# The shared expert of the attention stage in three fp32r passes of high and low parts

## Chip, cores and metric

The kernel runs on one core of a Trainium2 chip. The metric is the device time of one execution in microseconds; lower is better. The profile is of one execution on that core.

## What is computed

`x` is (16, 512, 256): 16 graphs of 512 nodes with 256 features, and `adj` holds a 512 x 512 weighted adjacency for each. Four blocks follow one another, each adding to `x`: a three-layer graph convolution, a mixture of 8 experts (top 2), a graph attention of 8 heads, and a mixture of 64 experts (top 2) with a shared expert. The change is in the last block's shared expert:

```
xf = layernorm(x).reshape(-1, 256)
...
shared = jax.nn.silu(xf @ sw1) * (xf @ sw3) @ sw2     # sw1, sw3: 256 x 256, sw2: 256 x 256
return (shared + routed).reshape(bs, slen, d)
```

The attention block, beside whose work the shared expert runs, is for each graph and head

```
attn = jnp.tanh(A[:, None] * jnp.einsum('bhnj,bhmj->bhnm', Xc, Xp))
Xh = jnp.einsum('bhnm,bhmk->bhnk', attn, Xp)
...
return jax.nn.relu(out)
```

## The kernel before

Five phases run one after another: `gcn_phase`, `moe0_phase`, `attention_phase`, `moe1_phase`, `combine_phase`. The names of their tiles begin with a_, b_, c_, d_ and e_ in the profile. The change is in `attention_phase` alone (c_, from about 1042 to 1948 us).

That phase is a pipeline over the 16 graphs, written out by hand for each engine: a queue of instructions for TensorE (`pe`), ScalarE (`act`), VectorE (`dve`), GpSimd (`pool`) and SyncE (`sp`), tied by semaphores. `pairs` runs the first and last two graphs straight and the others in a loop, two graphs a turn. Each engine works in order: an instruction that waits holds up all behind it.

One graph `b` is eight units `u` (two groups of four heads, four blocks of 128 nodes), each in two halves `c` (two heads each). For each half, TensorE makes scores (`scores`, L1294, three fp32r products into `p_s`), VectorE multiplies them by the adjacency (`products`, L1755), ScalarE applies tanh (`tanhs`, L1564), and TensorE multiplies by the projected values (`values`, L1307, into `p_o`). Scores of unit `u+1` are issued as soon as the product of unit `u` has freed the same half of `p_s`; `values` of unit `u-1` follow in the first half. VectorE's product of a unit also waits until `values` of two units before have read the `att` buffer.

The rest of the work is fitted between the halves. TensorE has `side_a(u)` after the first half's scores and before `values`, and `side_b(u)` after the second half's scores. ScalarE has a side after each tanh. VectorE has one `side(u)` after the two products of a unit. Three graphs are in flight: in the turn of graph `b` the sides project graph `b+1` (`turn`, `wide` with `wp`, `project_c`, `turn_back`), and for graph `b-1` they add the attention output (`add_attention`), normalise (`stats3`, `apply3`), transpose (`turn` of `xn3`), route (`logits`, `exps`, `scores_of`, `best_of`, `members_of`) and do the first part of the shared expert: `wide` with `ws1` and `ws3`, `silus`, `gate_shared`. For graph `b-2` they finish it: the second `gate_shared`, `count_before`, `places_of`, then `down` (the product with `ws2`, L1345) and `add_shared`. `late` marks turns that have a graph `b-2`, graphs 2 to 15.

The places that matter below, in TensorE's order:

- unit 0: `count_before`, `values(7)` of the graph before, then `down(0)` in `side_b`
- unit 1: `turn_back` of `ot`, `values`, then `down(1)` in `side_b`
- unit 5, second half: `wide(ws1, 0)`; unit 6, first half: `wide(ws3, 0)`; unit 7: `wide(ws1, 1)` in the first half, `wide(ws3, 1)` in the second

and in VectorE's:

- unit 0: `gate_shared(b-2, 1)`, `places_of`, `stats1`
- unit 1: `add_shared(b-2, 0)`, `add_attention`, `stats3`, `apply1`
- unit 2: `add_shared(b-2, 1)`, `apply3`
- unit 4: one `split_projection`; unit 5: `add_attention`, `split_c`, `split_projection`, `scores_of`
- unit 6: `gate_shared(b-1, 0)`, `best_of`; unit 7: `members_of`, `split_c`

`p_w` has three banks that all side products share. `exact` (L117 to 121) multiplies in three fp32r passes: high by high, high by low, low by high; `low_part` (L125) makes a low part by subtracting the high part, which a ScalarE copy to fp32r has made. The scores, `project_c` and the routed experts use it already. `wide` and `down` multiply plain fp32; the compiler makes two instructions of each such product, so a `wide` is four in the profile and a `down` eight.

Of the kernel before, what the change touches and what calls it, by code (L numbers as in the profile page):

```python
# [1070 lines left out]
def attention_phase(nc, a, m, sb):  # L1071
# [3 lines left out]
    with ExitStack() as ctx:  # L1075
# [10 lines left out]
        cd = sb(ctx, "c_cd", [P, GRP, P])  # L1086
# [11 lines left out]
        xt3 = sb(ctx, "c_xt3", [P, KD, N])  # L1098
        st1, mv1, rs1 = sb(ctx, "c_st1", [P, T, 6]), sb(ctx, "c_mv1", [P, T, 2]), sb(ctx, "c_rs1", [P, T])
# [39 lines left out]
        cd_split = sem("cd_split")  # L1139
# [11 lines left out]
        R1, R2 = 6, 11  # L1151
# [7 lines left out]
        def _(sp):  # L1159
# [11 lines left out]
            for dst, name in ((wp[:], "wp"), (bpc[:], "bpc"), (wg[:], "wg"), (ws1[:], "ws1"),  # L1171
                              (ws3[:], "ws3"), (ws2[:], "ws2")):
                sp.dma_start(dst, a[name]).then_inc(s_w, 16)
# [112 lines left out]
        def _(pe):  # L1286
# [83 lines left out]
            def graph(q, h, first, last):  # L1370
# [6 lines left out]
                def side_a(u):  # L1377
                    if u == 0 and late:
                        pe.wait_ge(member_ready, b - 1)
                        pe.wait_ge(sh_ready, KHS * (b - 2) + 2)  # L1380
                        count_before(pe, m, count, member, count_done)
                    if u == 1 and post:
# [5 lines left out]
                        turn_back(ot[:, 1], 2, back_done)  # L1388
# [18 lines left out]
                    if u == 4 and not last:  # L1407
                        pe.wait_ge(xpt_ready, GRP * (b + 1) + 1)
                        if post:
                            pe.wait_ge(xt3_ready, KD * b)  # L1410
                        turn_back(xpf[:, 0], 2, xp_done)
                    if u == 5:
# [3 lines left out]
                        turn_back(ot[:, 0], z, back_done)  # L1416
                    if u == 6 and post:
                        pe.wait_ge(x3_ready, GRP * b + 1)
                        wide(ws3, 0, xt3, z, up_done)
                    if u == 7 and post:  # L1420
                        if not last:
                            pe.wait_ge(xp_ready, GRP * (b + 1) + 2)
                        wide(ws1, 1, xt3, 2, up_done)

                def side_b(u):
                    if u == 0 and late:
                        pe.wait_ge(hs_ready, KHS * (b - 1))
                        pe.wait_ge(xct_lo, GRP * b + GRP)
                        down(0, z)
# [11 lines left out]
                    if u == 3 and not last:  # L1441
                        if post:
                            pe.wait_ge(xt3_ready, KD * (b - 1) + 1)
                        wide(wp, 1, xt, z, xpt_done)
                    if u == 4 and post:
                        pe.wait_ge(xt3_ready, KD * b)
# [7 lines left out]
                    if u == 5 and post:  # L1454
                        pe.wait_ge(sg_ready, b)
                        wide(ws1, 0, xt3, w, up_done)
# [3 lines left out]
                    if u == 6 and not last:  # L1460
                        pe.wait_ge(xpt_lo, GRP * (b + 1) + 2)
                        if post:
                            pe.wait_ge(sh_ready, KHS * (b - 1) + 1)
                        project_c(1 - h, 1, w)
                    if u == 7 and post:
                        pe.wait_ge(hs_ready, KHS * (b - 1) + 1)
                        wide(ws3, 1, xt3, z, up_done)
# [21 lines left out]
            pe.wait_ge(cd_split, 2)  # L1489
# [5 lines left out]
            pe.wait_ge(sh_ready, KHS * (B - 1))  # L1495
# [3 lines left out]
            turn_back(ot[:, 1], 2, back_done)  # L1499
            pe.wait_ge(hs_ready, KHS * (B - 1))  # L1500
# [6 lines left out]
            pe.wait_ge(xt3_ready, KD * B)  # L1507
            pe.wait_ge(x4_ready, TB * (B - 1))
            logits(1)
            wide(ws1, 0, xt3, 0, up_done)  # L1510
            wide(ws3, 0, xt3, 2, up_done)
            pe.wait_ge(sg_ready, B)
            wide(ws1, 1, xt3, 1, up_done)
            pe.wait_ge(sh_ready, KHS * (B - 1) + 1)
            wide(ws3, 1, xt3, 0, up_done)
            pe.wait_ge(hs_ready, KHS * (B - 1) + 1)
            pe.wait_ge(member_ready, B)
            count_before(pe, m, count, member, count_done)
            pe.wait_ge(hs_ready, KHS * B)
# [4 lines left out]
        def _(act):  # L1524
            act.wait_ge(s_w, 16 * NL)
            act.wait_ge(init, 4)
            act.activation(cdh[:], cd[:], ACT.Copy).then_inc(cd_split, 1)
# [614 lines left out]
```

## Time and profile before

| | |
|---|---|
| median of 3 runs | 2394.15 us (2393.25 to 2413.09) |
| profiled execution by itself | 2397.83 us |
| its span, first to last instruction | 2396.0 us |
| mean granted TensorE clock | 0.934 |
| TensorE busy | 2066.4 us (86%) |
| TensorE weight loads | 1519.6 us (63%) |
| VectorE busy | 1587.7 us (66%) |
| ScalarE busy | 1215.9 us (51%) |
| GpSimd busy | 1070.8 us (45%) |

The shares are averages over five phases. In 40 slices of the span, the attention stage is slices 18 to 32: TensorE's busy tenths are 9 or 8 nearly throughout, VectorE's 7. The granted clock is a mean over a stretch of full speed (2.4 GHz, 1.00) and half speed (1.2 GHz, 0.50). A TensorE instruction's duration includes time in which the next is already under way, so its cost in a stream is read from start to start.

### The profile page before, as it was taken

The numbers are of one execution on the slowest core, as the hardware profiler recorded it, in microseconds if no ns is written. First come the engines' busy times: TensorE is split into PE (matmuls) and PEld (weight loads), VectorE is DVE, ScalarE is ACT, GpSimd is POOL, SyncE is SP. The second block draws the span as 40 slices with busy tenths as digits, with TensorE's granted clock in tenths as the row PEclk, the third lists the DMA queues.
The fourth block names the chain that finished last, engine by engine and source line by source line (L and its number), as shares of the span: only waits on it lengthen the run. The fifth ranks groups of instructions, "written<-read, shape, count | busy, mean of one in ns | idle before, by whom it ended". The sixth has DMA issues, their size and how long they took to land. (4 is left out here: it accounts for less than half of the span.)

```text
span 2396.0 us, 40158 instructions
## 1 busy us (share of the span) xinstructions
PE 2066.4 (86%) x12272; PEld 1519.6 (63%) x12272; DVE 1587.7 (66%) x3412; ACT 1215.9 (51%) x1745; POOL 1070.8 (45%) x1233
## 2 busy tenths in 40 slices
PE   5999999917999999948999999999999859999940
PEld 4999998816888888833444444444444448888830
DVE  5777777624666666626677777777677747766747
ACT  3444444305666666625555555555555427777730
POOL 2355555532333333344245544444552137777750
PEclk9999999958999999978999999989998979999975
DMA  6344444124555555423122121111121025655549
GB/s 268 134 160 164 164 164 173 46 107 157 180 179 184 175 177 177 150 92 106 53 75 70 60 104 60 53 55 54 56 72 39 3 82 185 192 169 185 189 130 353
DMA packets 160812, 311.14 MB, mean 130 GB/s; under 512 B 37164, under 2 KB 100753, under 8 KB 156656
## 3 DMA queue, kind: packets, MB, share of 16 engines
q1 hardware_dynamic: 128688, 268.01, 33.1%
q0 software_dynamic: 32064, 42.40, 5.2%
q8 instruction: 30, 0.49, 0.1%
q14 instruction: 30, 0.25, 0.0%
HBM read 203.93 MB, written 152.12 MB: 149 GB/s over the span
## 5 line engine op out<-in xcount | busy, mean ns | idle before, releaser
L1564 ACT ACTIVATE c_att<-c_att 128x1024 f32<-128x1024 f32 x256 | 270.8, 1058 | 286.9 <-DVE c_att L1755 284.3
L1755 DVE TENSOR_TENSOR c_att<-c_p_s,adj 128x1024 f32<-128x1024 f32 x256 | 300.1, 1212 | 102.8 <-PE c_p_o L1307 93.1
L868 POOL DMA_INDIRECT moe_y<-b_y,b_goal x156 | 166.2, 1066 | 356.5 <-DVE b_y L950 318.8
L1998 POOL DMA_INDIRECT moe_y<-d_y,d_goal x256 | 257.5, 1006 | 116.2 <-issue 53.5
L1294 PEld LDWEIGHTS c_p_s<-c_xcth,c_xpth 32*128 32x128 f32 x512 | 48.5, 187 | 248.2 <-DVE c_att L1755 125.0
L119 PE MATMUL b_p_y<-b_w2h,b_hh 128*128 128x256 f32 x624 | 182.1, 292 | 7.0 <-DVE b_hl L125 5.8
L1294 PE MATMUL c_p_s<-c_xcth,c_xpth 32*128 32x512 f32 x512 | 131.3, 510 | 64.1 <-DVE c_att L1755 62.8
L125 DVE TENSOR_TENSOR b_hl<-b_ht,b_hh 128x512 fp32r<-128x512 f32 x156 | 108.0, 693 | 100.6 <-ACT b_ht L1064 100.6
L120 PE MATMUL b_p_y<-b_w2l,b_hh 128*128 128x256 f32 x624 | 174.5, 280 | 0.0
L121 PE MATMUL b_p_y<-b_w2h,b_hl 128*128 128x256 f32 x624 | 174.4, 280 | 0.0
L335 POOL DMA_INDIRECT moe_in<-a_xn,a_rows x128 | 141.6, 1106 | 57.5 <-issue 29.2
L1255 POOL DMA_INDIRECT moe_in<-c_xn,c_rows x128 | 129.1, 1009 | 53.8 <-issue 39.5
L1307 PE MATMUL c_p_o<-c_att,c_xp 128*32 128x512 f32 x1024 | 148.6, 655 | 0.0
L125 DVE TENSOR_TENSOR d_xl<-d_p_tr,d_xh 128x1024 fp32r<-128x1024 f32 x64 | 78.4, 1225 | 89.3 <-ACT d_xh L1959 89.3
L1326 PE MATMUL c_p_w<-c_xt,c_ws 128*128 128x512 f32 x256 | 132.8, 646 | 1.6 <-DVE c_att L1755 1.6
L152 POOL TENSOR_SCALAR c_rs<-c_mv 128x4 f32<-128x4 f32 x32 | 7.7, 241 | 275.6 <-DVE c_mv L145 275.6
L119 PE MATMUL b_p_h<-b_xh,b_w1h 128*128 128x512 f32 x312 | 124.3, 398 | 3.6 <-DVE b_w1l L125 3.6
L119 PEld LDWEIGHTS b_p_y<-b_w2h,b_hh 128*128 128x128 f32 x624 | 117.6, 189 | 15.1 <-DVE b_hl L125 15.1
L121 PE MATMUL b_p_h<-b_xh,b_w1l 128*128 128x512 f32 x312 | 124.0, 398 | 0.0
L120 PE MATMUL b_p_h<-b_xl,b_w1h 128*128 128x512 f32 x312 | 124.0, 397 | 0.0
L1215 POOL TENSOR_SCALAR c_g<-c_g,c_ggate 128x256 f32<-128x256 f32 x128 | 117.8, 932 | 9.8 <-DMA c_g<-moe_y 6.8
L1063 ACT ACTIVATE b_hh<-b_p_h,b_b 128x512 fp32r<-128x512 f32 x156 | 107.5, 689 | 27.9 <-PE b_p_h L121 12.7
(235 smaller groups left out, 6035.8 us busy)
## 6 DMA issues: line engine op xcount, KB each, us to landing
b_w<-in_moe_w SPq DMA_DIRECT2D x78, 512.0 KB, 4.8
moe_in<-a_zeros SPq DMA_DIRECT2D x65, 520.0 KB, 11.4
d_xin<-moe_in SPq DMA_DIRECT2D x64, 520.0 KB, 3.5
adj<-in_adj SPq DMA_DIRECT2D x32, 1024.0 KB, 7.2
b_xin<-moe_in SPq DMA_DIRECT2D x39, 520.0 KB, 6.2
c_g<-moe_y SPq DMA_DIRECT2D x32, 512.0 KB, 4.7
moe_y<-c_zeros SPq DMA_DIRECT2D x32, 512.0 KB, 7.0
d_w<-in_moe_w SPq DMA_DIRECT2D x64, 256.0 KB
```

Source lines behind the costliest of these rows:

```text
L119: pe.matmul(out, lh, rh, start=start, stop=False)
L120: pe.matmul(out, lh, rl, start=False, stop=False)
L121: return pe.matmul(out, ll, rh, start=False, stop=stop)
L125: return dve.tensor_tensor(low, whole, high.bitcast(F32), ALU.subtract)
L335: pool.indirect_dma_start(out=m["moe0_in"], out_offset=bass.IndirectOffsetOnAxis(ap=rows[:, h, k, t:t + 1], axis=0), in_=xn2[:, h, t, :], ...
L868: pool.indirect_dma_start(out=m["moe0_y"], out_offset=bass.IndirectOffsetOnAxis(ap=goal[:, h, t:t + 1], axis=0), in_=y[:, h, t, :], in_off ...
L1294: mm = pe.matmul(p_s[:, i, :], left[r, s, tok], right[r, f, :], start=(n == 0), stop=(n == 2))
L1307: mm = pe.matmul(p_o[DH * i:DH * i + DH, :], xp[:, par, t, col:col + DH], att[:, u % 2, i, :], start=(t == 0), stop=(t == T - 1))
L1326: mm = pe.matmul(p_w[:, bank, :], w[:, k, f * P:(f + 1) * P], src[:, k, :], start=(k == 0), stop=(k == KD - 1))
L1564: act.activation(part, part, ACT.Tanh).then_inc(att_ready, 1)
L1755: dve.tensor_tensor(att[:, u % 2, 2 * c:2 * c + 2, :], p_s[:, 2 * c:2 * c + 2, :], adj[:, h, u % T, :].unsqueeze(1).broadcast_to([P, 2, N] ...
L1998: pool.indirect_dma_start(out=m["moe1_y"], out_offset=bass.IndirectOffsetOnAxis(ap=goal[:, h, t:t + 1], axis=0), in_=y[:, h, t, :], in_off ...
```

## The change

The shared expert's four up products (`wide` with `ws1`, `ws3`) become `up`, and `down` calls `exact`: three fp32r passes each. For that, the three weights are split once (copies on ScalarE, low parts on VectorE, in unit 1 of graph 0), the transposed normed input is split for each graph (`evac_turned3` makes two copies in place of one, `split_turned` the low part), and each of the two chunks of the gated hidden values is split (`shared_high` on ScalarE, `split_shared` on VectorE). TensorE's `down(0)` moves from the second half of unit 0 to the first half of unit 1, behind `turn_back`. To make room in memory, `ot` has one buffer for two, with a wait of `evac_values` for `back_done`, and the weights as loaded, and `cd`, lie in the buffer `xn3` that is used later. Semaphore counts follow.

```diff
-        ws1, ws3 = sb(ctx, "c_ws1", [P, KD, HS]), sb(ctx, "c_ws3", [P, KD, HS])
-        ws2 = sb(ctx, "c_ws2", [P, KHS, D])
+        ws1 = sb(ctx, "c_ws1h", [P, KD, HS], F32R), sb(ctx, "c_ws1l", [P, KD, HS], F32R)
...
+        xt3h, xt3l = sb(ctx, "c_xt3h", [P, KD, N], F32R), sb(ctx, "c_xt3l", [P, KD, N], F32R)
...
-        ot = sb(ctx, "c_ot", [P, GRP, N])
+        ot = sb(ctx, "c_ot", [P, N])
+        shh, shl = sb(ctx, "c_shh", [P, KHS, N], F32R), sb(ctx, "c_shl", [P, KHS, N], F32R)
         sh = sb(ctx, "c_sh", [P, KHS, N])
+        cd = xn3[:, 1, 2:2 + GRP, 0:P]
+        raw = (xn3[:, 0, 0:2, 0:D], xn3[:, 0, 2:4, 0:D], xn3[:, 1, 0:2, 0:D])
...
+            def up(w, c, dst):
+                col = slice(c * P, (c + 1) * P)
+                for k in range(KD):
+                    mm = exact(pe, dst, (w[0][:, k, col], w[1][:, k, col]), (xt3h[:, k, :], xt3l[:, k, :]),
+                               k == 0, k == KD - 1)
+                mm.then_inc(up_done, 1)
...
             def down(c, bank):
                 for t in (2 * c, 2 * c + 1):
+                    tok = slice(t * P, (t + 1) * P)
                     for i in range(KHS):
-                        mm = pe.matmul(by_pair(bank)[:, t % 2, :], sh[:, i, t * P:(t + 1) * P], ws2[:, i, :],
-                                       start=(i == 0), stop=(i == KHS - 1))
+                        mm = exact(pe, by_pair(bank)[:, t % 2, :], (shh[:, i, tok], shl[:, i, tok]),
+                                   (ws2[0][:, i, :], ws2[1][:, i, :]), i == 0, i == KHS - 1)
                 mm.then_inc(down_done, 1)
...
-                        turn_back(ot[:, 1], 2, back_done)
+                        turn_back(ot, 2, back_done)
+                    if u == 1 and late:
+                        pe.wait_ge(hs_ready, SH * (b - 1))
+                        pe.wait_ge(xct_lo, GRP * b + GRP)
+                        down(0, z)
...
-                        wide(ws3, 0, xt3, z, up_done)
+                        up(ws3, 0, p_w[:, z, :])
...
-                        wide(ws1, 1, xt3, 2, up_done)
+                        up(ws1, 1, p_w[:, 2, :])
...
-                    if u == 0 and late:
-                        pe.wait_ge(hs_ready, KHS * (b - 1))
-                        pe.wait_ge(xct_lo, GRP * b + GRP)
-                        down(0, z)
...
+            def evac_turned3(b, k, bank):
+                act.wait_ge(tr3_done, KD * b + k + 1)
+                act.activation(xt3h[:, k, :], p_w[:, bank, :], ACT.Copy)
+                act.activation(xt3[:, k, :], p_w[:, bank, :], ACT.Copy).then_inc(xt3_ready, 1)
+
+            def shared_high(b, c):
+                act.wait_ge(hs_ready, SH * b + 2 * c + 1)
+                act.activation(shh[:, c, :], sh[:, c, :], ACT.Copy).then_inc(sh_ready, 1)
+
+            def split_shared_weights():
+                act.wait_ge(s_w, 16 * NL)
+                for dst, src in zip((ws1[0], ws3[0], ws2[0]), raw):
+                    act.activation(dst[:], src, ACT.Copy).then_inc(w_split, 1)
...
                 act.wait_ge(av_done, UNITS * b + T * f + T)
-                act.activation(ot[:, f, :], p_o[:], ACT.Relu).then_inc(ot_ready, 1)
+                if not (is_at(b, 0) and f == 0):
+                    act.wait_ge(back_done, GRP * b + f)
+                act.activation(ot[:], p_o[:], ACT.Relu).then_inc(ot_ready, 1)
...
+                    if u == 7 and post:
+                        shared_high(b - 1, 0)
 
                 def side_b(u):
+                    if u == 0 and post and not is_at(b, 1):
+                        shared_high(b - 2, 1)
...
+            def split_turned(b):
+                dve.wait_ge(xt3_ready, X3 * b + KD)
+                low_part(dve, xt3l[:], xt3[:], xt3h[:]).then_inc(xt3_ready, 1)
+
+            def split_shared(b, c):
+                dve.wait_ge(sh_ready, SH * b + 2 * c + 2)
+                low_part(dve, shl[:, c, :], sh[:, c, :], shh[:, c, :]).then_inc(hs_ready, 1)
+
+            def split_shared_weights():
+                dve.wait_ge(w_split, 5)
+                for w, src in zip((ws1, ws3, ws2), raw):
+                    low_part(dve, w[1][:], src, w[0][:]).then_inc(w_split, 1)
...
                         if not last:
                             stats1(b + 1)
+                        if late:
+                            split_shared(b - 2, 1)
                     if u == 1:
+                        if is_at(b, 0):
+                            split_shared_weights()
                         if late:
                             add_shared(b - 2, 0, z)
...
+                    if u == 4 and post:
+                        split_turned(b - 1)
...
+                        if post:
+                            split_shared(b - 1, 0)
...
             stats3(B - 1)
+            split_shared(B - 2, 1)
             add_shared(B - 2, 0, 0)
...
+            split_turned(B - 1)
             scores_of(B - 1)
             gate_shared(B - 1, 0, 2)
             best_of(B - 1)
+            split_shared(B - 1, 0)
             members_of(B - 1)
             gate_shared(B - 1, 1, 0)
             places_of(B - 1)
+            split_shared(B - 1, 1)
             own_places_of(B - 1)
```

## Rows read from the trace of the kernel before

**Rows 1.** The windows view, 13 graphs together, then two graphs alone

```profile
1168.70:1847.98 679.28, 628.00 (x3367) 302.82 (x3367) 505.93 (x1080) 363.61 (x456) 305.84 (x399) 0.96 0.19 63
...
1322.06:1372.16 50.10, 46.24 (x259) 22.60 (x259) 38.91 (x84) 27.90 (x36) 24.36 (x33) 1.00 0.20 70
1372.16:1424.15 51.99, 47.86 (x259) 23.31 (x260) 38.87 (x84) 28.01 (x36) 24.49 (x33) 0.97 0.19 64
```

**Rows 2.** The view of waits on TensorE, the same 13 graphs

```profile
PE c_p_s L1294 <- DVE c_att L1755: 50.0, 40, 2.1
```

**Rows 3.** The timeline of TensorE, units 7, 0, 1 of one clean graph

```profile
1329.83 1.98 PE L1326 MATMUL c_p_w<-c_xt,c_ws 128*128 128x512 f32 x4
1331.74 1.06 PE L1307 MATMUL c_p_o<-c_att,c_xp 128*32 128x512 f32 x8
...
1335.56 0.50 PE L1294 MATMUL c_p_s<-c_xcth,c_xpth 32*128 32x512 f32 x2
...
1338.86 2.00 PE L1345 MATMUL c_p_w<-c_ws,c_sh 128*128 128x256 f32 x8
1340.96 0.50 PE L1294 MATMUL c_p_s<-c_xcth,c_xpth 32*128 32x512 f32 x2
...
1341.87 0.66 PE L1320 MATMUL c_p_w<-consts,c_ot 128*128 128x128 f32 x4
1342.45 1.06 PE L1307 MATMUL c_p_o<-c_att,c_xp 128*32 128x512 f32 x8
...
1347.94 0.50 PE L1294 MATMUL c_p_s<-c_xcth,c_xpth 32*128 32x512 f32 x2 [1.61 <-DVE c_att L1755]
```

**Rows 4.** The timeline of VectorE, the same stretch

```profile
1332.98 2.36 DVE L1755 TENSOR_TENSOR c_att<-c_p_s,adj 128x1024 f32<-128x1024 f32 x2 [1.03 <-PE c_p_o L1307]
...
1339.72 2.32 DVE L1755 TENSOR_TENSOR c_att<-c_p_s,adj 128x1024 f32<-128x1024 f32 x2
1341.96 0.68 DVE L1676 TENSOR_TENSOR x<-x,c_p_w 128x512 f32 x1
...
1346.67 2.35 DVE L1755 TENSOR_TENSOR c_att<-c_p_s,adj 128x1024 f32<-128x1024 f32 x2
```

**Rows 5.** The timeline of TensorE, one `exact`, then two products of 256 columns

```profile
1364.57 0.48 PE L119 MATMUL c_p_w<-c_xpth,c_cdh 128*128 128x512 f32 x1
1364.89 0.39 PE L120 MATMUL c_p_w<-c_xptl,c_cdh 128*128 128x512 f32 x1
1365.12 0.40 PE L121 MATMUL c_p_w<-c_xpth,c_cdl 128*128 128x512 f32 x1
1365.44 0.51 PE L1294 MATMUL c_p_s<-c_xcth,c_xpth 32*128 32x512 f32 x2
...
2099.97 0.28 PE L120 MATMUL d_p_y<-d_wl,d_hh 128*128 128x256 f32 x1
2100.09 0.28 PE L121 MATMUL d_p_y<-d_wh,d_hl 128*128 128x256 f32 x1
```

**Rows 6.** The timeline of VectorE, units 4 and 5 of another graph

```profile
1519.32 2.36 DVE L1755 TENSOR_TENSOR c_att<-c_p_s,adj 128x1024 f32<-128x1024 f32 x2 [2.33 <-PE c_p_o L1307]
...
1524.98 0.68 DVE L125 TENSOR_TENSOR c_xctl<-c_p_w,c_xcth 128x512 fp32r<-128x512 f32 x1
1525.58 0.68 DVE L125 TENSOR_TENSOR c_xptl<-c_xpf,c_xpth 128x512 fp32r<-128x512 f32 x1
```

**Rows 7.** The groups of instructions, an evacuation (ScalarE) and a low part (VectorE)

```profile
L1531 ACT ACTIVATE c_xt<-c_p_w 128x512 f32<-128x512 f32 x56 | 31.6, 596 | 59.7 <-PE c_p_w L1314 59.6
...
L125 DVE TENSOR_TENSOR d_xl<-d_p_tr,d_xh 128x1024 fp32r<-128x1024 f32 x64 | 78.4, 1225 | 89.3 <-ACT d_xh L1959 89.3
```

**Rows 8.** The windows view, TensorE after three waits; PEclk is the granted clock

```profile
1139.88:1150.33 10.45, 10.45 (x32) 0.51 0.01 2
...
1347.94:1353.94 6.00, 6.00 (x34) 1.00 0.00 0
1398.28:1404.28 6.00, 6.00 (x30) 0.72 0.00 0
```

More of the change, by code:

```diff
@@ L1150, in attention_phase @@
         NL = 6 + HEADS
[L1151 removed]
+        R1, R2, X3, SH = 6, 11, KD + 1, 2 * KHS
         def is_at(b, n):
@@ L1170, in _ @@
             load_g(0)
-            for dst, name in ((wp[:], "wp"), (bpc[:], "bpc"), (wg[:], "wg"), (ws1[:], "ws1"),
-                              (ws3[:], "ws3"), (ws2[:], "ws2")):
+            for dst, name in ((wp[:], "wp"), (bpc[:], "bpc"), (wg[:], "wg"), (raw[0], "ws1"),
+                              (raw[1], "ws3"), (raw[2], "ws2")):
                 sp.dma_start(dst, a[name]).then_inc(s_w, 16)
@@ L1415, in side_a @@
                             pe.wait_ge(xpt_ready, GRP * (b + 1) + 2)
-                        turn_back(ot[:, 0], z, back_done)
+                        turn_back(ot, z, back_done)
                     if u == 6 and post:
                         pe.wait_ge(x3_ready, GRP * b + 1)
-                        wide(ws3, 0, xt3, z, up_done)
+                        up(ws3, 0, p_w[:, z, :])
                     if u == 7 and post:
@@ L1455, in side_b @@
                         pe.wait_ge(sg_ready, b)
-                        wide(ws1, 0, xt3, w, up_done)
+                        if at_one:
+                            pe.wait_ge(w_split, 8)
+                        pe.wait_ge(xt3_ready, X3 * b)
+                        up(ws1, 0, p_w[:, w, :])
                     if u == 5 and not last:
@@ L1462, in side_b @@
                         if post:
-                            pe.wait_ge(sh_ready, KHS * (b - 1) + 1)
+                            pe.wait_ge(sh_ready, SH * (b - 1) + 1)
                         project_c(1 - h, 1, w)
                     if u == 7 and post:
-                        pe.wait_ge(hs_ready, KHS * (b - 1) + 1)
-                        wide(ws3, 1, xt3, z, up_done)
+                        pe.wait_ge(hs_ready, SH * (b - 1) + 1)
+                        up(ws3, 1, p_w[:, z, :])
                 for u in range(UNITS):
@@ L1488, in _ @@
             pe.wait_ge(init, 4)
-            pe.wait_ge(cd_split, 2)
+            pe.wait_ge(w_split, 2)
             project_first()
@@ L1498, in _ @@
             pe.wait_ge(r2_step, R2 * (B - 2) + 2)
-            turn_back(ot[:, 1], 2, back_done)
-            pe.wait_ge(hs_ready, KHS * (B - 1))
+            turn_back(ot, 2, back_done)
+            pe.wait_ge(hs_ready, SH * (B - 1))
             down(0, 0)
@@ L1506, in _ @@
             turn(xn3[:, 1], 1, 2, tr3_done)
-            pe.wait_ge(xt3_ready, KD * B)
+            pe.wait_ge(xt3_ready, X3 * (B - 1) + KD)
             pe.wait_ge(x4_ready, TB * (B - 1))
             logits(1)
-            wide(ws1, 0, xt3, 0, up_done)
-            wide(ws3, 0, xt3, 2, up_done)
+            pe.wait_ge(xt3_ready, X3 * B)
+            up(ws1, 0, p_w[:, 0, :])
+            up(ws3, 0, p_w[:, 2, :])
             pe.wait_ge(sg_ready, B)
[L1513 to L1516, printed above, removed]
+            up(ws1, 1, p_w[:, 1, :])
+            pe.wait_ge(sh_ready, SH * (B - 1) + 1)
+            up(ws3, 1, p_w[:, 0, :])
+            pe.wait_ge(hs_ready, SH * (B - 1) + 1)
             pe.wait_ge(member_ready, B)
             count_before(pe, m, count, member, count_done)
-            pe.wait_ge(hs_ready, KHS * B)
+            pe.wait_ge(hs_ready, SH * B)
             down(0, 1)
@@ L1575, in side_a @@
                     if u == 3 and post:
-                        evac_turned(xt3, 0, z, tr3_done, xt3_ready, b - 1)
-                        evac_turned(xt3, 1, 2, tr3_done, xt3_ready, b - 1)
+                        evac_turned3(b - 1, 0, z)
+                        evac_turned3(b - 1, 1, 2)
                     if u == 4 and not last:
@@ L1589, in side_a @@
                         evac_c(b + 1, 1, w)
+                    if u == 7 and post:
+                        shared_high(b - 1, 0)
                 def side_b(u):
+                    if u == 0 and post and not is_at(b, 1):
+                        shared_high(b - 2, 1)
                     if u == 0 and post:
                         evac_values(b - 1, 1)
+                    if u == 1 and is_at(b, 0):
+                        split_shared_weights()
                     if u == 3 and not last:
@@ L1617, in _ @@
             pairs(act, B, graph)
+            shared_high(B - 2, 1)
             evac_values(B - 1, 1)
-            evac_turned(xt3, 0, 0, tr3_done, xt3_ready, B - 1)
-            evac_turned(xt3, 1, 2, tr3_done, xt3_ready, B - 1)
+            evac_turned3(B - 1, 0, 0)
+            evac_turned3(B - 1, 1, 2)
             exps(B - 1, 1)
             silus(B - 1, 0, 0)
+            shared_high(B - 1, 0)
             silus(B - 1, 1, 1)
+            shared_high(B - 1, 1)
         @block.vector
         def _(dve):
-            dve.memset(cd[:], 0.0).then_inc(init, 1)
+            dve.memset(cd, 0.0).then_inc(init, 1)
             dve.memset(member[:], 0.0).then_inc(init, 1)
             dve.wait_ge(s_w, 16 * NL)
-            dve.wait_ge(cd_split, 1)
-            low_part(dve, cdl[:], cd[:], cdh[:]).then_inc(cd_split, 1)
+            dve.wait_ge(w_split, 1)
+            low_part(dve, cdl[:], cd, cdh[:]).then_inc(w_split, 1)
             def stats1(b):
```

20 lines of the change are left out of this document (11 added, 9 removed).

## The prediction

> **What bounds the kernel now.** First the chain of waits: it holds only the closing combine stage and says nothing of the attention stage, so I went to the windows view, graph by graph. In the attention stage one graph is one turn of the pipeline. Over 13 graphs (1168.70 to 1847.98 us) TensorE is busy 628.0 of 679.3 us, VectorE 505.9, ScalarE 363.6 [rows 1]; that is 52.25 us a graph, 48.3 of it TensorE. This looks like a TensorE bound with 3.9 us of gaps. The view of waits says whose the gaps are: 50.0 us in 40 places, three in each graph, and all of them are `scores` waiting for a product that VectorE has yet to make [rows 2]. So the stage changes hands: where a unit's `side` on VectorE is long, VectorE sets the pace, else TensorE.
>
> The timelines of one clean graph show the places. TensorE waits before units 6 and 7, and 1.61 us before unit 2 (1347.94) [rows 3]. Around units 0 and 1 the two engines are level: TensorE ends `down(0)` about when VectorE ends the first product of unit 1, so `scores` at 1340.96 starts almost at once, and VectorE goes without a pause from 1339.72 over both products, `add_shared` at 1341.96 and the norms to the next products at 1346.67 [rows 3, 4]. Any delay of VectorE between 1337 and 1347 delays the graph.
>
> Third is the clock. A graph with granted clock 1.00 takes 50.10 us, one with 0.97 takes 51.99 [rows 1]. TensorE drops from 2.4 to 1.2 GHz after some of its waits.
>
> **The change part by part.**
>
> **Passes.** A plain fp32 `wide` takes 1.91 us from its start to the next instruction's (1329.83 to 1331.74) [rows 3]. Of `exact`, three products of 512 columns take 0.87 us from start to start, two neighbours being 0.23 apart, so a call costs about 0.17 us on top; at 256 columns neighbours are 0.12 apart [rows 5]. `up` is six of the former: 6 x 0.23 + 0.17 = 1.57, a saving of 0.34 each, four in a graph. `down` is twelve of the latter: 12 x 0.118 + 0.17 = 1.58, for 2.00 as the duration of the old one [rows 3], some 0.33 saved, two in a graph. TensorE does 2.0 us less in a graph. It is worth that only where TensorE sets the pace.
>
> **Units 5 and 6.** `up` of `ws1` chunk 0 and `ws3` chunk 0 end earlier, and TensorE then waits longer: the next product hangs on VectorE, in unit 5 on `add_attention`, two splits and `scores_of`, in unit 6 on the silu and `best_of`. Worth nothing; the gaps before units 6 and 7 grow by 0.34.
>
> **Unit 7.** Here VectorE has slack: its products at 1332.98 stood idle 1.03 us until `values` was done [rows 4]. `up(ws1, 1)` lets `values` end 0.34 earlier; `split_shared(0)` takes 0.60 of the slack (the step between two such passes, 1524.98 to 1525.58 [rows 6]), which 1.03 - 0.34 = 0.69 just covers. Both `up`s count: the next graph starts 0.68 us earlier. If that cover were gone, each 0.1 us over it would cost 0.1 a graph.
>
> **Units 0 and 1.** I count from the start of `scores` at 1335.56. Before, VectorE begins the products of unit 1 at 4.16 (1339.72), TensorE's `scores` follow at 5.40 (1340.96), VectorE's `add_shared` at 6.40, its products of unit 2 at 11.11 (1346.67), TensorE at 12.38 (1347.94) [rows 3, 4]. Now `split_shared(1)` stands behind `stats1` in VectorE's queue: 0.60 more, products at 4.76, `scores` at 4.76 + 1.24 = 6.00. `down(0)` is moved out of the gap that TensorE has after 3.30 (1338.86) to behind `scores` of unit 1 and `turn_back`: it starts at 6.00 + 0.91 + 0.58 = 7.49 and ends at 9.07. VectorE is in order: `add_shared(0)` heads `side(1)` and waits for it, from 7.0 to 9.17, with `add_attention`, `stats3`, `apply1` and the products of unit 2 queued behind. Those took 4.71 from `add_shared` to the products, so 13.88, and TensorE restarts at 15.15 in place of 12.38. Cost: 2.77 us in each of the graphs 2 to 15, 14 of them, 38.8 us. TensorE's two gaps there become 2.7 (from 3.30 to 6.00) and 2.6 us. VectorE's product of unit 2 is late next; nothing hides this.
>
> **Other additions.** `split_turned` (1.2 us, 1024 columns [rows 7]) sits in unit 4, after which VectorE has stood idle 2.33 us before the next products, for TensorE's `values` [rows 6]; free, at most 1.2 a graph without that. ScalarE takes four more copies a graph of about 0.6 us [rows 7]. It is busy 363.6 of 679.3 us [rows 1]. Two of the copies come ahead of a tanh and the projection's evacuation, which `turn_back` in unit 4 awaits; the tanh itself is asked for only by `values` a unit later. Free; without the cover up to 1.2 a graph. The wait of `evac_values` for `back_done` holds up ScalarE's later tanhs if it binds, but the `turn_back` that it names is half a graph old. The shared buffers move no DMA to another place.
>
> **Once only.** In graph 0 VectorE waits in unit 1 for the three weight copies on ScalarE (behind two tanhs, then 3 x 0.6) and subtracts thrice (3 x 0.6): about 4 us. At the end, `split_shared` and the later `down`s (2 x 1.58) come before `add_shared`, and `apply3`, the last graph's routing and its scatters follow; with `evac_turned3` and the last two splits against faster `up`s, about 5 us, 3 to 8.
>
> **The clock.** No row shows a gap of 2.7 us in unit 1, so this is bounded by the nearest restarts. Of 13 restarts into unit 2 read over their first 6 us, three stand at 1.00 and ten below; seven of the ten at 0.72, which is 6.0 x 0.28 = 1.7 us lost [rows 8]. The three had waited 1.6 us (the one shown 1.61 [rows 3]); all seven restarts after 1.77 us or more were low. The worst, after 3.36 us, ran 10.45 us at 0.51: 5.1 lost [rows 8]. The new gap before unit 1 thus loses between 0 and 3.1 us (all of the 3.07 from `scores` to the end of `down(0)` at half clock); I take 1.7. Before unit 2, nine of the twelve restarts from 1244 us on lose it already, so three in twelve are new: 0.4. Together 14 x 2.1 = 29.4. For the longer gaps of units 6 and 7 I add nothing, 0 to 0.9 a graph.
>
> The Trainium skill ("TensorE: Matmul & The Clock Gate", section "Why this matters for your kernels") counts only waits longer than any forecast here as a danger for the clock; by it the 29.4 would be 0. The trace disagrees: the fall came after waits of 1.77 to 2.07 us too.
>
> **Sum.** 38.8 - 15 x 0.68 = 28.6 for the pipeline, 9 once, 29.4 for the clock: 67 us. The profiled execution took 2397.83 us by itself (span 2396.0), so 2464.8; it lies 3.7 above the median, so 2461.
>
> **The rivals.** (1) The longer gaps cost no clock beyond today's: 2397.8 + 37.6 - 3.7 = 2432. For it: three restarts after 1.6 us stayed at 1.00. Against it: none after 1.77 or more did. (2) The low stretches grow, as after 3.36 us (5.1 - 1.7 = 3.4 us more, at every second of the new gaps: 1.7), and units 6 and 7 fall too (0.5): 2.2 us more in 14 graphs, 2492. (3) Faster: TensorE sets the pace and the 2.0 us come through in 15 graphs, 2394 - 30 = 2364. The mechanism is that `down(0)`, in its new place, is finished before VectorE reaches `add_shared`; it decides from the point where VectorE arrives later than 9.1 on the count above. It arrives at 7.0, and the 1.61 us that TensorE already waits for that side speak against it [rows 3]. (4) Gain and loss cancel: the wait for `down(0)` costs half of what I say and no clock; within 1%. (5) Three passes are no cheaper than plain fp32: `project_c` contradicts that [rows 5], and it would add only 0.68 x 15 = 10 us, inside the range.
>
> **How the numbers follow.** Forecast 0.55, with a range of its own of 2440 to 2485; rival 1 0.22, rival 2 0.10, rival 3 0.05, rival 4 0.08. The range runs from 2422 (rival 1 with the once-only costs near nothing) to 2490, leaving out rivals 3 and 4 and part of 2. Runs of this kernel spread by about 1% (2393.25 to 2413.09), so 1% is what counts as a change: faster 0.05, same 0.08, slower 0.87.
>
> **What would show it.** In the changed profile: `up` at 1.57 and `down` at 1.58 from start to start; VectorE's `add_shared` waiting some 2 us for `down` in every graph from 2 on; two TensorE gaps of 2.6 to 2.7 us before units 1 and 2; a granted clock below the 0.96 of now [rows 1] with low stretches in unit 1; a graph of 54 to 56 us in place of 52.25. I am wrong if VectorE's `add_shared` finds `down(0)` done, or if the clock stays at its level through the new gaps.

## The result: 1.038 times as long, inside the range, with one term that the forecast did not have

The changed kernel takes 2488.48 us (median of 4 runs, 2480.31 to 2500.0), the kernel before beside it 2393.7: a ratio of 1.038, interval 1.0313 to 1.0448. The forecast was 2461, its range 2422 to 2490. The profiled execution took 2480.31 us with a span of 2478.4, so 82.4 more than the span of before, where 67 had been forecast. It was the fastest of the four; between the medians it is 94.8.

The windows view of the profile after, the same 13 graphs as in [rows 1], then one graph like the clean one there, then the graph behind it (stretch, length, busy us of PE, PEld, DVE, ACT, POOL, granted clock, DMA share, GB/s):

```profile
1172.01:1925.93 753.92, 639.76 (x3576) 346.94 (x3576) 537.50 (x1119) 387.05 (x508) 311.21 (x399) 0.90 0.17 57
1345.59:1400.70 55.11, 47.21 (x276) 26.23 (x277) 41.46 (x87) 29.75 (x40) 24.74 (x33) 0.94 0.19 63
1400.70:1464.25 63.55, 51.92 (x276) 27.71 (x277) 41.43 (x87) 29.74 (x40) 25.09 (x33) 0.84 0.15 53
```

The 13 graphs take 74.6 us more than in [rows 1], 58.0 each. A good graph takes 55.1 where the good one of before took 50.1, and every second graph in the middle of the stage takes 60 to 63. The granted clock is 0.90 for 0.96. The head of the stage adds 3.3 us (1172.01 against 1168.70), what follows the 13 graphs the remaining 4.5.

The view of waits on TensorE for these graphs, where before had 50.0 us in 40 places, none over 2.1 [rows 2]:

```profile
PE c_p_s L1298 <- DVE c_att L1809: 115.3, 55, 5.6
```

The timeline of TensorE in the good graph, units 7 to 2, which answers to [rows 3]:

```profile
1353.37 0.50 PE L119 MATMUL c_p_w<-c_xt3h,c_ws1h 128*128 128x512 f32 x1
...
1354.97 1.07 PE L1311 MATMUL c_p_o<-c_att,c_xp 128*32 128x512 f32 x8
...
1358.45 0.50 PE L1298 MATMUL c_p_s<-c_xcth,c_xpth 32*128 32x512 f32 x2
...
1364.46 0.49 PE L1298 MATMUL c_p_s<-c_xcth,c_xpth 32*128 32x512 f32 x2 [2.64 <-DVE c_att L1809]
...
1366.41 0.56 PE L119 MATMUL c_p_w<-c_ws2h,c_shh 128*128 128x256 f32 x1
...
1368.88 1.07 PE L1311 MATMUL c_p_o<-c_att,c_xp 128*32 128x512 f32 x8
...
1374.85 0.52 PE L1298 MATMUL c_p_s<-c_xcth,c_xpth 32*128 32x512 f32 x2 [2.38 <-DVE c_att L1809]
```

And of VectorE, which answers to [rows 4]:

```profile
1362.62 0.66 DVE L125 TENSOR_TENSOR c_shl<-c_sh,c_shh 128x512 fp32r<-128x512 f32 x1
1363.19 2.34 DVE L1809 TENSOR_TENSOR c_att<-c_p_s,adj 128x1024 f32<-128x1024 f32 x2
1368.99 0.69 DVE L1730 TENSOR_TENSOR x<-x,c_p_w 128x512 f32 x1 [3.45 <-PE c_p_w L121]
...
1373.58 2.35 DVE L1809 TENSOR_TENSOR c_att<-c_p_s,adj 128x1024 f32<-128x1024 f32 x2
```

Read them together. `up` takes 1.60 us from start to start (1353.37 to 1354.97; forecast 1.57). The split of the shared part ends VectorE's unit 0; then come TensorE's gap of 2.64 us before unit 1, `down(0)` in its new place, `add_shared` waiting for it, and the second gap of 2.38. From the `scores` of unit 0 to those of unit 2 it is 16.40 us; the forecast counted 15.15, and 12.38 was the count of before. What it lacks stands in the same rows: `down(0)` takes 2.47 us (1366.41 to 1368.88) in place of 1.58, and `scores` and the turn ahead of it 1.95 in place of 1.49 (1364.46 to 1366.41). The granted clock over these two stretches is 0.60 and 0.63, and so the wait is 3.45 and not 2.2.

What the forecast did not have at all is in the timeline of VectorE at the end of every second graph:

```profile
1410.55 0.68 DVE L125 TENSOR_TENSOR c_shl<-c_sh,c_shh 128x512 fp32r<-128x512 f32 x1
1417.83 2.36 DVE L1809 TENSOR_TENSOR c_att<-c_p_s,adj 128x1024 f32<-128x1024 f32 x2 [6.61 <-issue]
```

"issue" means that the profile shows nothing that VectorE waited for. What lies between the two rows is the end of one turn of VectorE's loop over graphs and the start of the next, its back edge. From 1350 to 1800 us there are four such stalls; the view of waits on VectorE for that stretch has (us in all, times, longest)

```profile
DVE c_att L1809 <- issue: 25.5, 4, 6.8
```

and its view of DMA queues (packets, MB, share of 16 engines)

```profile
q14 instruction: 20, 0.16, 0.1%
```

The same stretch of the kernel before has neither line: no such wait, no packet on the instruction queue. Now there are five packets in each turn, 0.16 MB in 20, so some 8 KB each. The loop has six turns and so five back edges; the first, near 1299 us, has no such wait, and what spares it was not found. The loop's body is 284 VectorE instructions in the program as built before (numbers 1125 to 1408 of the engine's program), 293 now (1136 to 1428).

### The profile page after: what moved, and what is told of

Same layout as the page of the kernel before. It is cut to its first block and busy times, and to the rows that moved or that the text cites. A ratio compares the mean times of both kernels' runs of the same rounds, so it can differ in the third digit from the quotient of the medians.

```text
span 2478.4 us, 40861 instructions
## 1 busy us (share of the span) xinstructions
PE 2078.5 (84%) x12528; PEld 1572.5 (63%) x12528; DVE 1626.3 (66%) x3463; ACT 1247.5 (50%) x1812; POOL 1076.9 (43%) x1233
## 5 line engine op out<-in xcount | busy, mean ns | idle before, releaser
L1311 PE MATMUL c_p_o<-c_att,c_xp 128*32 128x512 f32 x1024 | 158.7, 696 | 0.0
L1259 POOL DMA_INDIRECT moe_in<-c_xn,c_rows x128 | 132.0, 1031 | 53.6 <-issue 39.2
L120 PEld LDWEIGHTS b_p_y<-b_w2l,b_hh 128*128 128x128 f32 x624 | 117.5, 188 | 0.0
```

Source lines behind the costliest of these rows:

```text
L120: pe.matmul(out, lh, rl, start=False, stop=False)
L1259: pool.indirect_dma_start(out=m["moe1_in"], out_offset=bass.IndirectOffsetOnAxis(ap=rows[:, par, k, t:t + 1], axis=0), in_=xn3[:, par, t, ...
L1311: mm = pe.matmul(p_o[DH * i:DH * i + DH, :], xp[:, par, t, col:col + DH], att[:, u % 2, i, :], start=(t == 0), stop=(t == T - 1))
```

## The experiments

The theory has three parts: P, the place of `down(0)` and of the split that it needs; C, the clock that falls behind TensorE's gaps; F, instructions that are fetched again at the loop's back edge. Ratios are to runs of the kernel before on the same chip, with their intervals. The clock and the graphs are those of the profiled execution from 1350 to 1800 us; a graph's time is taken from its first `c_fits` on VectorE to that of the next.

| run | median us | ratio | clock | graphs, us |
|---|---|---|---|---|
| before | 2393.7 | 1 | 0.96 | 50.1, or 52 to 55 |
| changed | 2488.48 | 1.038 (1.0313 to 1.0448) | 0.89 | 54.3 to 57.3, 60.5 to 63.2 at the back edge |
| e0_changed_again | 2491.55 | 1.0405 (1.0362 to 1.0448) | 0.88 | 54.3 to 56.2, 60.1 to 62.4 at the back edge |
| e1_shift_after | 2462.86 | 1.0265 (1.0219 to 1.0311) | 0.89 | 54.5 to 58.5 |
| e2_shift_before | 2407.1 | 1.0041 (1.0019 to 1.0064) | 0.97 | 50.1, 55.6 to 55.9 at the back edge |
| e3_down_back | 2454.03 | 1.023 (1.0186 to 1.0274) | 0.86 | 53.3 to 55.1, 55.3 to 61.4 at the back edge |
| e4_split_early | 2446.95 | 1.0209 (1.0164 to 1.0253) | 0.90 | 51.5 or 54.6, 58.2 to 62.3 at the back edge |
| e5_split_early_shift | 2422.33 | 1.0114 (1.0084 to 1.0144) | 0.89 | 54.6 |
| e6_fill_unit0 | 2459.11 | 1.025 (1.0206 to 1.0295) | 0.93 | 52.2 to 55.4, 59.0 to 61.9 at the back edge |
| e7_up_only | 2392.1 | 0.9987 (0.9966 to 1.0008) | 0.97 | 51.2 |
| e8_all_fill | 2382.06 | 0.995 (0.9935 to 0.9965) | 1.00 | 50.0 |
| e9_up_only_fill | 2386.48 | 0.997 (0.9956 to 0.9984) | 0.97 | 51.1, a few 49.5 or 52.7 |
| e10_before_fill | 2390.39 | 0.998 (0.9963 to 0.9997) | 0.96 | 50.1 to 53.6 |
| e11_up_only_all_fill | 2368.56 | 0.9881 (0.986 to 0.9902) | 1.00 | 49.6 |

**The back edge.** The first two runs move VectorE's loop and touch nothing in it, in the changed kernel and in the one before (there with 30 in place of 72). Each `own_wait` is one semaphore increment.

```diff
             dve.memset(member[:], 0.0).then_inc(init, 1)
+            for _ in range(72):
+                own_wait(dve, mark_dve)
             dve.wait_ge(s_w, 16 * NL)
```

> The changed kernel with 72 semaphore increments put ahead of VectorE's stage, where it waits for the weights anyway; the loop of VectorE keeps its 293 instructions and only lies 72 places later in the program. Rival F0 (the stall is a wait that the profile doesn't name, for the adjacency or a semaphore, or comes with the number of instructions in the body): the stalls stay and the time is within 5 us of the changed kernel's, about 2485.

> The kernel before with 30 semaphore increments put at the same place; its loop of 284 VectorE instructions, otherwise untouched, ends 30 places later, beyond the point where the changed kernel's ends. Theory F: four stalls of some 6.6 us appear at the back edges of a kernel that has none of the change, with five instruction packets in each turn; +20 to +30 us, about 2414 to 2424. Rival F0 (the stall belongs to the added work, its waits or the length of the body): nothing changes, 2390 to 2398.

In e1 the wait for issue is gone from 1350 to 1800 us and the instruction queue has one packet there. The ratio falls from 1.038 and 1.0405 in the two sets to 1.0265, by 27 to 34 us, a little more than the 22 to 28 expected. In e2, without any of the change, the instruction queue has 20 packets there and the view of waits on VectorE has the stalls:

```profile
DVE c_att L1757 <- issue: 19.7, 4, 5.1
```

So F is shown, in both directions, and neither the added work nor the loop's length makes the stall. Its price is not that of the stall alone: e2 loses 8 us where I had expected 20 to 30, for 19.7 us of stalls. Its back-edge graphs take 55.6 to 55.9; in the kernel before, the four graphs at that place take 52.0 to 54.8 already, with low stretches of the clock in them, and the four graphs between take 50.1 each where they took 50.1 to 55.2. In e2 the stall took in part the place of those low stretches.

**The place of `down(0)`.** First TensorE's part alone, then VectorE's split ahead of the statistics too, then both with the loop moved as in e1.

```diff
                 def side_a(u):
...
-                    if u == 1 and late:
-                        pe.wait_ge(hs_ready, SH * (b - 1))
-                        pe.wait_ge(xct_lo, GRP * b + GRP)
-                        down(0, z)
...
                 def side_b(u):
+                    if u == 0 and late:
+                        pe.wait_ge(hs_ready, SH * (b - 1))
+                        pe.wait_ge(xct_lo, GRP * b + GRP)
+                        down(0, z)
...
-                        if not last:
-                            stats1(b + 1)
                         if late:
                             split_shared(b - 2, 1)
+                        if not last:
+                            stats1(b + 1)
```

> The changed kernel with the first down product issued by TensorE in unit 0 again, after the second scores, as in the kernel before; all else, the split of the shared part on VectorE behind the statistics too, as in the changed one. Theory P (my largest term: add_shared(0) on VectorE waits for the moved product, 2.2 us in each of 14 graphs, and TensorE's longer gaps lower its clock in unit 1): the wait before add_shared goes from 3.5 to under 1 us, the gap before unit 2 from 2.4 to under 1; 31 us from the wait and up to 15 from the clock, so -30 to -45 us, about 2443 to 2458. Rival P0 (VectorE's own added instructions set the loss, and the wait is only where it shows): the wait moves to the products of the next unit, and the time falls by less than 10 us, to 2478 or more. The four stalls at the back edges stay by either.

The timeline of VectorE in a good graph of e3:

```profile
1355.24 0.66 DVE L125 TENSOR_TENSOR c_shl<-c_sh,c_shh 128x512 fp32r<-128x512 f32 x1
1355.82 2.35 DVE L1809 TENSOR_TENSOR c_att<-c_p_s,adj 128x1024 f32<-128x1024 f32 x2
1358.14 0.69 DVE L1730 TENSOR_TENSOR x<-x,c_p_w 128x512 f32 x1
1360.88 0.69 DVE L1707 TENSOR_TENSOR x<-x,c_p_w 128x512 f32 x1 [2.05 <-PE c_p_w L1324]
```

The wait before `add_shared` is gone and the time fell by 36 us against the first ratio of the changed kernel, as P expects; but one instruction further `add_attention` now waits 2.05 us. TensorE's timeline has why: it stood 1.50 us for the split, and `down(0)` then ran where unit 1's `scores` and the turn should have been.

> As the run that put the first down product back into unit 0, and VectorE's split of the shared part moved ahead of the statistics of the next graph in unit 0. That run's trace shows the product starting only when the split ends, and unit 1's scores, the turn and add_attention(1) behind it, with a wait of 2.05 us before add_attention(1) in a clean graph of 55.0 us. Theory P (TensorE's part of unit 0 has a gap into which the product fits, if its input is there in time): the wait before add_attention(1) goes, a clean graph takes 52 to 53.5 us, and the time falls by another 15 to 30 us, to a ratio of 1.011 to 1.017. Rival P0 (VectorE's own work and the clock set the graph's time): the wait moves on again and the ratio stays at 1.020 or above.

> As the run before it in this set, with the 72 semaphore increments ahead of VectorE's stage as well. Theory: the product's place, the split's place and the back edge are separate causes, so this takes another 15 to 27 us off that run and ends at a ratio of 1.000 to 1.010. Rival (the stall at the back edge only takes the place of other waits in its graph, as the kernel before with its loop moved suggests, which lost 8 us for four stalls of 5 us): 0 to 10 us off.

> The changed kernel as it is, timed beside the others of this set; any theory expects the ratio to the kernel before that was measured first, 1.038, within its interval of 1.031 to 1.045.

e4 divides the theories badly. The mechanism is P's. The views of waits on VectorE from 1350 to 1800 us have for `add_attention`, in e3 and then in e4:

```profile
DVE x L1707 <- PE c_p_w L1324: 31.7, 16, 2.7
...
DVE x L1707 <- PE c_p_w L1324: 23.5, 10, 2.7
```

In each of them 21 us in eight places belong to unit 5; those of unit 1 fall from 10.7 us in eight places to 2.4 in two, and three graphs take 51.4 to 51.5. The time is the rival's: 1.0209, no different from e3, since the other graphs take 54.6 or have the back edge. From e0 to e4, on one chip, it is 44.6 us. e5 takes another 24.6 off e4, as F expects, and ends just above the ratio I gave; it settles at 54.6 in every graph, not at 51.5. So something that neither P nor F names held 3 us of each.

**The clock.** TensorE is given work that nobody uses, ahead of the waits. In e6, the changed kernel with an `up` more in unit 0:

```diff
                 def side_b(u):
+                    if u == 0 and late:
+                        pe.wait_ge(xct_lo, GRP * b + GRP)
+                        for k in range(KD):
+                            exact(pe, p_w[:, z, :], (ws1[0][:, k, 0:P], ws1[1][:, k, 0:P]), (xt3h[:, k, :], xt3l[:, k, :]),
+                                  k == 0, k == KD - 1)
```

> The changed kernel with one more product of the size of an up (six matmuls, some 1.6 us) issued by TensorE in unit 0 after the second scores, into a bank that the first down product overwrites later; its result is used by nobody, and VectorE and ScalarE do what they did. Theory C (the clock term: the gap of 2.6 us before unit 1 is what lets the clock fall in unit 1, and that costs 1.7 to 2.1 us in each of 14 graphs): the gap shrinks to about 1 us, the granted clock in units 1 and 2 is near 1, the first down product takes 1.6 instead of 2.5 us, and the time falls by 15 to 30 us, to 2458 to 2473, although TensorE does more. Rival C0 (the low clock lies beside VectorE's work and costs nothing, or comes of the gap before unit 2): within 8 us of the changed kernel, or up to 10 us slower where the added product delays unit 1's scores.

TensorE in a graph of e6, the `scores` of units 0, 1 and 2, and between the last two the start of `down(0)` and what follows it:

```profile
1361.04 0.50 PE L1298 MATMUL c_p_s<-c_xcth,c_xpth 32*128 32x512 f32 x2
...
1367.05 0.50 PE L1298 MATMUL c_p_s<-c_xcth,c_xpth 32*128 32x512 f32 x2 [1.05 <-DVE c_att L1814]
...
1368.36 0.36 PE L119 MATMUL c_p_w<-c_ws2h,c_shh 128*128 128x256 f32 x1
...
1369.96 1.06 PE L1311 MATMUL c_p_o<-c_att,c_xp 128*32 128x512 f32 x8
...
1375.93 0.50 PE L1298 MATMUL c_p_s<-c_xcth,c_xpth 32*128 32x512 f32 x2 [2.38 <-DVE c_att L1814]
```

VectorE's `add_shared` in it:

```profile
1370.07 0.69 DVE L1735 TENSOR_TENSOR x<-x,c_p_w 128x512 f32 x1 [1.94 <-PE c_p_w L121]
```

With the clock held through unit 1 (1.00 from 1361.04 to 1375.93) the count of the forecast is there nearly to the letter: 1.60 us for `down(0)` (forecast 1.58), 14.89 us from unit 0 to unit 2 (counted 15.15), a wait of 1.94 (counted 2.17). And the kernel that does more is faster by 31 to 37 us (from 1.038 and 1.0405 to 1.025), a little beyond C's upper end.

e8 does the same to e5 at three gaps:

```diff
                     if u == 1 and late:
+                        for t in (2, 3):
+                            tok = slice(t * P, (t + 1) * P)
+                            for i in range(KHS):
+                                exact(pe, by_pair(w)[:, t % 2, :], (shh[:, i, tok], shl[:, i, tok]),
+                                      (ws2[0][:, i, :], ws2[1][:, i, :]), i == 0, i == KHS - 1)
                         down(1, w)
...
+                        exact(pe, p_w[:, w, :], (ws1[0][:, 0, 0:P], ws1[1][:, 0, 0:P]), (xt3h[:, 0, :], xt3l[:, 0, :]),
+                              True, True)
                         up(ws1, 0, p_w[:, w, :])
...
+                        exact(pe, p_w[:, w, :], (cdh[:, 1, :], cdl[:, 1, :]),
+                              (xpth[:, of(1, 1 - h), :], xptl[:, of(1, 1 - h), :]), True, True)
                         project_c(1 - h, 1, w)
```

> As the run with the early split, the product in unit 0 and the shifted loop, which settled at 54.6 us a graph with its clock low for two to three stretches in each, in units 1 and 2 and again in units 6 and 7; TensorE does more work there that nobody uses: the second down product twice in unit 1, three extra matmuls each in units 5 and 6, each in the gap that TensorE has there (2.02, 1.13 and 1.52 us before the next scores). Theory C (what is left of the loss is the clock, and the gaps cause it): the low stretches in units 6 and 7 and most of those in units 1 and 2 go, the graph takes 51 to 52 us, and the ratio falls from 1.011 to 0.995 to 1.003. Rival C0 (what is left is VectorE's and ScalarE's added work): the ratio stays at 1.008 or above.

The windows view of e5: its middle, 6.88 us behind a wait of 1.13 us before unit 6, 6 us behind 1.52 before unit 7, 6 us behind 2.02 before unit 2:

```profile
1350.00:1800.00 450.00, 410.18 (x2264) 213.49 (x2260) 340.20 (x711) 242.84 (x318) 203.69 (x258) 0.89 0.18 61
1494.63:1501.51 6.88, 5.36 (x31) 2.66 (x31) 4.33 (x16) 4.38 (x6) 5.46 (x9) 1.00 0.41 124
1501.51:1507.51 6.00, 6.00 (x27) 2.63 (x27) 4.44 (x8) 3.58 (x5) 1.59 (x2) 0.72 1.05 359
1521.92:1527.92 6.00, 6.00 (x29) 2.86 (x30) 4.72 (x8) 3.78 (x5) 0.00 (x0) 0.66 0.00 0
```

And of e8, the middle, and the last two of these places, now behind waits of 0.83 and 0.55 us:

```profile
1350.00:1800.00 450.00, 424.84 (x2640) 240.62 (x2639) 372.04 (x775) 266.79 (x351) 220.59 (x289) 1.00 0.19 65
...
1382.20:1388.20 6.00, 6.00 (x34) 3.25 (x34) 5.87 (x9) 4.49 (x6) 2.38 (x3) 1.00 1.10 382
1401.04:1407.04 6.00, 6.00 (x34) 2.94 (x36) 5.80 (x10) 4.13 (x5) 0.00 (x0) 1.00 0.00 0
```

The clock is 1.00 throughout, a graph takes 50.0 us for 54.6, and 40 us go (2422.33 to 2382.06). All the three-pass products of the change are in e8, with `down(0)` in its old place, and it is faster than the kernel before (interval 0.9935 to 0.9965). What e5 still lost was the clock.

**The up products alone.** e7 keeps `up` in three passes, leaves `down` plain and where it was, makes no parts of `sh` and `ws2`, and has the loop moved. In short, against the changed kernel:

```diff
-                        mm = exact(pe, by_pair(bank)[:, t % 2, :], (shh[:, i, tok], shl[:, i, tok]),
-                                   (ws2[0][:, i, :], ws2[1][:, i, :]), i == 0, i == KHS - 1)
+                        mm = pe.matmul(by_pair(bank)[:, t % 2, :], sh[:, i, t * P:(t + 1) * P], ws2[:, i, :],
+                                       start=(i == 0), stop=(i == KHS - 1))
```

e9 puts half of a `down(1)` ahead of `down(1)` in unit 1, e10 does that to the kernel before, e11 adds e8's matmuls of units 5 and 6 to e9.

```diff
                     if u == 1 and late:
+                        for i in range(KHS):
+                            pe.matmul(by_pair(w)[:, 0, :], sh[:, i, 2 * P:3 * P], ws2[:, i, :],
+                                      start=(i == 0), stop=(i == KHS - 1))
                         down(1, w)
```

> Only the four up products of a graph in three fp32r passes; the down products stay plain fp32 in their old places, the high and low parts of the shared part and of the second weight are not made, and the 72 semaphore increments keep VectorE's loop clear of the packet limit. Theory by my terms: 0.68 us less in unit 7 of 15 graphs (-10), about +3 at the head, the split of the turned input hidden in unit 4, so 2385 to 2394, a ratio of 0.995 to 0.999. Rival C (what TensorE no longer does in units 6 and 7 lengthens its gaps there and lowers the clock, so the gain is given back): ratio 1.003 to 1.015.

> The run with the up products alone, which settled at 51.2 us a graph with one low stretch in each, after a gap of 1.71 us before unit 2's scores; two more plain fp32 matmuls, half a down product that nobody uses, in unit 1 ahead of the second down product. Theory C: the gap becomes 0.7 us, the low stretch goes, a graph takes 49.5 to 50.2 us, and the time falls by 12 to 20 us, to 2372 to 2382, a ratio of 0.990 to 0.995, faster than both kernels. Rival: the added matmuls only delay the second down product and the time stays within 5 us of 2392.

> The kernel before with the same two matmuls in unit 1 and nothing of the change. Theory C: its graphs with a low stretch in units 1 and 2 (52 us against 50.1 without) become like the clean ones, -10 to -20 us, a ratio of 0.992 to 0.996. Rival: the same as before, as 50.1 us has already no room in it and the low stretches come from elsewhere.

> The run with the up products alone and the filled gap in unit 1, where the low stretch had only moved from unit 2 to unit 6 or 7 (graphs of 51.0 to 51.2 us, and of 49.2 to 49.5 where none fell in), with the three added matmuls each in units 5 and 6 too, as in the run that filled all the gaps of the whole change. Theory C: no low stretch is left in the loop, a graph takes 49.2 to 49.5 us, some 1.7 less in about ten graphs, so 12 to 20 us less than that run: 2366 to 2376, a ratio of 0.989 to 0.993, the fastest of all. Rival: a low stretch appears at a third place, or the added matmuls delay unit 6 and 7, and the ratio stays at 0.996 to 1.000.

e7 is level with the kernel before, as my terms have it, which the interval can't tell from no change. Its windows behind a wait of 1.53 us before unit 7, and of 1.71 before unit 2:

```profile
1486.50:1492.50 6.00, 6.00 (x34) 3.24 (x34) 5.23 (x8) 4.08 (x5) 2.35 (x3) 1.00 1.09 372
1504.98:1510.98 6.00, 6.00 (x30) 3.12 (x31) 4.22 (x8) 3.18 (x5) 0.00 (x0) 0.72 0.00 0
```

The wait that costs clock in e5 (1.52 us, 0.72) costs none here (1.53 us, 1.00). When e9 fills the gap before unit 2, the low stretch only moves to some 25 us behind `c_fits`, in units 6 and 7, and most graphs stay at 51.1. By the ratios e9 gains 4 us on e7, where I had expected 12 to 20, and the intervals overlap, so the time is nearly the rival's. e10 gains 4 on the kernel before, less than I had expected too, and its clock is that of before: there the low stretch moved as well, to waits of 1.21 us before unit 7, behind which the clock is 0.50 to 0.72 over 6 us in seven of the eight graphs. Only with all the gaps filled, in e11, is the clock 1.00 and every graph 49.5 to 49.8: 0.9881, the fastest of all, a little beyond the expectation.

## Why the prediction was right, and what it lacked

**Passes, units 5 to 7, once.** Right. `up` takes 1.60 us; TensorE's gaps before units 6 and 7 are 1.34 and 1.54 us. e7 supports the small gain of unit 7 but can't show its size. The head cost 3.3 us (about 4 counted), the end 4.5 with the last graph's share.

**Units 0 and 1.** The step "VectorE's `add_shared` waits for the moved `down(0)`" was right in mechanism and size: 14.89 - 12.38 = 2.51 us a graph at full clock, in e6, for 2.77. Over graphs 2 to 15 of the changed kernel the wait is 1.94 to 1.96 us where the clock ahead of it is 1.00, and up to 4.33 where it is 0.50. e3 and e4 removed most of it, 44.6 us with what hung on it.

**The clock.** Right as a term: e6 and e8 show that the clock is a cause, and of what size. Rival 1 falls with them, and with it the clock rule that the prediction cited from the Trainium skill ("TensorE: Matmul & The Clock Gate", section "Why this matters for your kernels"): none of the gaps that e8 filled was longer than 2.02 us. Of the 74.6 us in 13 graphs the stalls are 25.5 and the pipeline (2.51 - 0.68) x 13 = 23.8; 25.3 are left, 1.95 a graph for the 2.1 counted. That rest is worked out, and that it comes so near is in part luck, since it holds more than the two places of the forecast. Wrong was the sentence "For the longer gaps of units 6 and 7 I add nothing": in four of the eight graphs from 1350 to 1800 us the clock of the changed kernel fell there too, behind waits of 1.34 or 1.54 us, to 0.72 over 6 us, so 1.7 us each or some 0.8 a graph, and in e5 it fell there in every graph. Two of the four, one before each unit:

```profile
1400.70:1406.70 6.00, 6.00 (x27) 2.62 (x27) 3.45 (x15) 4.35 (x5) 5.20 (x9) 0.72 0.08 22
...
1588.18:1594.18 6.00, 6.00 (x27) 2.62 (x27) 4.65 (x8) 3.52 (x5) 2.35 (x3) 0.72 1.08 376
```

The kernel before had shown this already, behind a wait of 1.21 us before unit 7, and it had shown that the length of a wait does not decide alone: 1.61 us before unit 2 left the clock at 1.00 at 1347.94 [rows 8] and not at 1555.25.

```profile
1481.11:1487.11 6.00, 6.00 (x14) 2.17 (x18) 2.96 (x6) 3.06 (x4) 2.34 (x3) 0.51 1.10 373
1555.25:1561.25 6.00, 6.00 (x30) 2.99 (x31) 4.15 (x8) 3.18 (x4) 0.00 (x0) 0.72 0.00 0
```

**The missing term.** No step asked where VectorE's longer program would lie. I counted its added instructions by their durations only; nine more in the loop and eleven ahead of it moved the loop's end from 1408 to 1428, and four back edges then stood 25.5 us in the profile, 27 to 34 by e1. Without it the profiled execution, the fastest of four, would have stood at about +57; between medians e1, which has all of the change and no stall in that stretch, stands at +64.1 (2462.86 against 2398.74), where the sum gave 67. That the range held the result is luck: its upper end had been set for a slower clock, and the median of 2488.48 lies within it by less than 2 us. The Trainium skill ("Runtime: NRT & Kernel Launch", section "Instruction fetch mechanics") says that a taken branch to instructions that are no longer held waits for a fetch. The traces agree, and add that the place decides and not the length: from 1350 to 1800 us, loops that end at 1408, 1489 and 1500 have at most one packet, those that end at 1428 and 1438 fetch five in each turn. Where the limit lies between 1408 and 1428, and what the start of the loop has to do with it, was not tried.

**Rivals 2 to 5.** Rival 2's time, 2492, is the nearest of all, but it is the stalls that bring the result there. Part of its mechanism is seen, the falls in units 6 and 7; e1 has them in every graph from 1350 to 1800 us and stands at +64.1, where rival 2 asks for +98. Rival 4 fails by the ratio of 1.038. Rival 3 fails: `add_shared` waited for a `down` in 14 places, 47.1 us in all. Rival 5 fails by the 1.60 of `up`.

**Open.** The kernel before with all three gaps filled was not run, so how much of e8's and e11's lead belongs to the three passes and how much to the clock that the kernel before loses as well (52.25 us a graph on average, 50.1 at best) isn't settled; the good graphs, 50.1 before, 50.0 in e8 and 49.6 in e11, suggest that little of e8's does. Why one gap of 1.5 or 1.6 us lowers the clock and another does not was not found either.

## What to carry to other kernels

Before an operation is split over more engines, follow the in-order queue of the engine that sets the pace: one product moved by half a unit cost more than all the passes saved. Where the granted clock is below 1.00 inside a pipelined stage, try filling TensorE's gaps with work of no use, all of them at once, before judging any change: here it was worth 40 us of 2422. And when a loop's body grows, look at its back edge for a wait on nothing and for packets of the instruction queue; a few instructions put ahead of the loop can remove them, or cause them.

## What the hardware showed that was not expected

A back edge of VectorE's loop that fetches its instructions again stands 4.8 to 7.6 us, at all back edges but the first, with five packets of some 8 KB in a turn; 30 increments of a semaphore ahead of the loop cause it in one kernel, 72 remove it in the other. TensorE's clock fell behind a wait of 1.52 us in one kernel and held behind one of 1.53 us in another; closing one gap moved the low stretch to the next.
